# A mixed attention and expert kernel: the early tiles' order of work is rearranged

**Profile.** How to read it: one execution, slowest core, us unless ns; L and a number is a source line. 1 busy time by engine, 2 the same in 40 slices (tenths; PEclk the granted TensorE clock), 3 DMA queues, 4 the chain that set the end, 5 groups by cost and what they waited for, 6 DMA issues and landing times.

```text
span 557.9 us, 13264 instructions
## 1 busy us (share of the span) xinstructions
PE 492.6 (88%) x4385; PEld 308.2 (55%) x4385; DVE 402.7 (72%) x1437; ACT 339.6 (61%) x788; POOL 311.2 (56%) x466
## 2 busy tenths in 40 slices
PE   7999999878448888898889899999999999889996
PEld 4477677667324443453454455455544553577874
DVE  4777886469998787999876879778787894135325
ACT  7587664556105655566667568767665657657753
POOL 3421066637596998436219983869908336254540
PEclk9999999899757999999999999999999999999999
DMA  7998011737110000000000000010100001775506
GB/s 215 365 352 266 2 44 50 253 126 253 49 47 4 14 12 4 14 13 4 15 12 6 13 14 13 6 29 21 34 16 4 27 32 43 234 249 170 198 16 189
DMA packets 46004, 47.79 MB, mean 86 GB/s; under 512 B 8787, under 2 KB 37593, under 8 KB 45936
## 3 DMA queue, kind: packets, MB, share of 16 engines
q1 hardware_dynamic: 42928, 41.37, 23.6%
q0 software_dynamic: 3008, 5.58, 2.8%
HBM read 11.32 MB, written 19.48 MB: 55 GB/s over the span
## 4 chain that ended last, share of the span: by engine, by line
PE 60%; DVE 17%; issue 9%; POOL 5%; DMA 4%; ACT 3%; SPq 1%; DVEq 0%; POOLq 0%; ACTq 0%
PE BANK L1766 5%; PE BANK L1869 5%; PE BANK L1814 5%; PE BANK L1844 4%; PE BANK L1722 4%; PE BANK L1734 4%; PE BANK L1948 3%; PE BANK L1872 3%; POOL OH L695 3%; PE BANK L1875 2%; PE BANK L1819 2%; PE BANK L1749 2%; DVE M L1340 2%; DVE QST L1388 2%; PE BANK L1839 2%
## 5 line engine op out<-in xcount | busy, mean ns | idle before, releaser
L1029 ACT ACTIVATE PT<-BANK 128x256 f32<-128x256 f32 (+2 forms) x352 | 160.1, 489 | 106.4 <-PE BANK L1844 81.6
L695 POOL TENSOR_SCALAR OH<-IOTA,POS 128x128 bf16<-128x128 bf16 x240 | 139.8, 607 | 1.4 <-DVE POS L1356 1.0
L1383 DVE CUSTOM_DVE_ANT_0 XN_a<-BANK,BANDQ 128x256 f32<-128x256 f32 (+1 forms) x128 | 62.3, 487 | 26.1 <-PE BANK L1814 22.7
L1383 DVE CUSTOM_DVE_ANT_0 XN_c<-BANK,BANDQ 128x384 f32<-128x384 f32 (+1 forms) x128 | 62.3, 487 | 11.8 <-PE BANK L1814 10.6
L703 POOL TENSOR_TENSOR SUM<-NRM 128x128 f32<-128x128 f32 x16 | 7.3, 457 | 100.8 <-DVE NRM L1404 100.8
L1869 PE MATMUL BANK<-PT,V 128*32 128x256 f32 (+1 forms) x512 | 47.7, 444 | 2.0 <-ACT OS L1038 0.4
L1388 DVE TENSOR_REDUCE QST<-BANK 128x4 f16<-128x512 f32 x64 | 42.1, 690 | 8.8 <-PE BANK L1819 8.2
L724 POOL DMA_INDIRECT yt_late<-QKV,IDY x31 | 30.4, 980 | 27.4 <-DVE QKV L1257 22.7
L1766 PE MATMUL BANK<-XNT_ALL,W 128*128 128x512 f32 x96 | 45.5, 598 | 0.0
L902 ACT ACTIVATE PT<-BANK 128x512 f32<-128x512 f32 x48 | 28.0, 599 | 19.2 <-PE BANK L1766 18.9
L1839 PE MATMUL BANK<-BANDK,IDB 128*128 128x256 bf16 x128 | 35.2, 275 | 0.1
(11 more groups left out here) (366 smaller groups left out, 1292.3 us busy)
## 6 DMA issues: line engine op xcount, KB each, us to landing
xs_late<-W SPq DMA_DIRECT2D x1, 6984.0 KB, 38.9
xs_early<-W SPq DMA_DIRECT2D x1, 4680.0 KB, 18.6
KZB<-W SPq DMA_DIRECT2D x16, 256.0 KB, 2.4
KZC<-W SPq DMA_DIRECT2D x15, 256.0 KB, 2.3
PT<-W SPq DMA_DIRECT2D x11, 256.0 KB, 2.3
QKV<-xs_late SPq DMA_DIRECT2D x31, 72.0 KB, 2.2
W<-w SPq DMA_DIRECT2D x2, 1024.0 KB, 8.6
QKV<-xs_early SPq DMA_DIRECT2D x23, 72.0 KB, 2.0
```

The source lines that it names most:

```text
L695: last = nc.gpsimd.tensor_scalar(OH[g % 2][:, i, t, :], IOTA[:, :], POS[:, t, c:c + 1], None, ALU.is_equal)
L1029: nc.scalar.activation(PT[u % PT_RING][:, 0:w], P2_BANK[u % SCORE_RING][:, 0:w], ACT.Exp, scale=SCALE).then_inc(S["exp_done"], 1)
L1383: nc.vector.tensor_tensor_reduce(out=JUNK[v % 2][:, 0:n], in0=P1_BANK[v % SCORE_RING][:, 0:n], in1=BANDQ[:, off:off + n], scale=1.0, scala ...
```

**Timings so far.**

| | before |
|---|---|
| time, median of 3 | 558.71 us |
| profiled execution, time | 559.76 us |
| profiled execution, span | 557.9 us |
| mean granted TensorE clock | 0.969 |
| TensorE busy in the span | 492.6 us (88%) |
| VectorE busy | 402.7 us (72%) |
| ScalarE busy | 339.6 us (61%) |
| GpSimd busy | 311.2 us (56%) |

**Task.**

```python
# x: (4, 512, 128) f32; every stage is residual
x = x + haar_attention(layernorm(x))     # "a": QKV, 3-level Haar transform, products, back
x = x + ffn(layernorm(x))                # "g": 8 experts, top 2 of each row
x = x + attention_b(layernorm(x))        # "c", then local, top-k and global attention
x = x + ffn(layernorm(x))                # "t": the same experts again

def attention_b(x):                      # 16 heads of 8
    q, k, v = heads(x @ Wq.T + bq), heads(x @ Wk.T + bk), heads(x @ Wv.T + bv)
    local = softmax(q k^T * scale, banded to |i - j| <= 128) v
    top_idx = top_k((x @ Ws.T + bs).transpose, 512 * 0.25)       # 128 rows per head
    top  = softmax(q k[top_idx]^T * scale) v[top_idx]
    glob = softmax(q k[:64]^T * scale) v[:64]
    return ((local + top + glob) / 3) @ Wo.T + bo

def ffn(x):
    w = top-2 of softmax(x @ Wg), divided by their sum, 0 elsewhere
    return sum_e w[:, e] * (square(relu(x @ W1[e])) @ W2[e])
```

**Modification.** The constants place work beside pairs and tiles. Routes, row numbers and tables of the early wave move one pair ahead, with the gate's six parts in one pair instead of two; sequence 0's normalization, turn and QKV move one pair ahead. The turn of sequence 1 and the scores move in front of or into tile 0, its QKV to tiles 4 to 8, the rounds from tile 4 on to tile 2 on. The first part of values goes from GpSimd to ScalarE. The spread of group 0's keys is issued behind all tile loads. GpSimd's one-hot matrices of group 1 wait for VectorE's of group 0. For sequences 2 and 3 the fifth QKV use (values of the global rows) joins the fourth in one bank, and the later rounds lie at other units.

```diff
-MORE_ROUNDS = {(g, u) for g in range(1, 5) for u in (1, 4, 6, 9, 12, 15, 17, 20)}
+MORE_ROUNDS = {(g, u) for g in range(1, 5) for u in (1, 3, 5, 8, 11, 12, 15, 20)}
-GATE_SPREAD = ((0, 1, 2), (3, 4, 5))
+GATE_SPREAD = ((0, 1, 2, 3, 4, 5),)
-ROUTE_PAIR, SLOTS_PAIR = {7: 2, 10: 3}, {7: 2, 10: 3}
-TABLE_PAIR = {11: (0, 1), 12: (2,)}
+ROUTE_PAIR, SLOTS_PAIR = {6: 2, 9: 3}, {6: 2, 9: 3}
+TABLE_PAIR = {10: (0, 1), 11: (2,)}
-C_TILE, SCORES_TILE, QK_TILE = 2, 3, {5: 0, 6: 1}
-ROUNDS_TILE = {i: 1 + i % 2 for i in range(4, NT_EARLY)}
-VALUES_TILE = {6: 0, 9: 1, 12: 2, 15: 3}
-SPREAD_TILE = 11
+SCORES_TILE, QKV_TILE, QK_TILE, VALUE_TILE = 0, 4, {5: 0, 6: 1}, 2
+ROUNDS_TILE = {i: 1 + i % 2 for i in range(2, NT_EARLY)}
+VALUES_TILE = {6: 1, 10: 2, 14: 3}
-        (1, 7): ("qkv", 2, 0), (1, 11): ("qkv", 2, 1), (1, 16): ("qkv", 2, 2), (1, 18): ("qkv", 2, 3), (2, 7): ("qkv", 2, 4),
-        (2, 16): ("qkv", 3, 0), (3, 7): ("qkv", 3, 1), (3, 16): ("qkv", 3, 2), (4, 7): ("qkv", 3, 3), (4, 11): ("qkv", 3, 4)}
+        (1, 6): ("qkv", 2, 0), (1, 17): ("qkv", 2, 1), (2, 6): ("qkv", 2, 2), (2, 17): ("qkv", 2, 3),
+        (3, 6): ("qkv", 3, 0), (3, 17): ("qkv", 3, 1), (4, 6): ("qkv", 3, 2), (6, 7): ("qkv", 3, 3)}
...
+        def global_at(c):
+
+            return T if c < EARLY.first else T - 1
...
# SyncE, early tile loads
-                if n == SPREAD_TILE:
-
-                    sp.wait_ge(S["misc_free"], free("qk", 0) + 1)
-
-                    sp.wait_ge(S["heads_zero"], 3)
-                    spread(0, 0, KS0, KEYS_IN[0])
                 tile_load(EARLY, n, read[n % READ])
 
+            sp.wait_ge(S["misc_free"], free("qk", 0) + 1)
+
+            sp.wait_ge(S["heads_zero"], 3)
+            spread(0, 0, KS0, KEYS_IN[0])
             results(EARLY)
...
# GpSimd
-                    if b:
-
-                        pool.wait_ge(S["value_hi"], b)
-                    else:
-                        nc.gpsimd.tensor_copy(v32[:, :, :, 0:DH], v)
-                        link(nc.gpsimd.tensor_copy(v3[:, :, :, 0, :], v))
+                    pool.wait_ge(S["value_hi"], b + 1)
...
-            pool.wait_ge(S["sel_done"], 1)
+            pool.wait_ge(S["onehot_dve"], 1)
             onehot(1)
...
# ScalarE
+            c_turned(1)
             for i in range(NT_EARLY):
                 tile_step(EARLY, i)
-                if i == C_TILE:
-                    c_turned(1)
                 if i == SCORES_TILE:
                     scores_out(0)
+                if i == VALUE_TILE:
+                    value_first_parts(0)
...
                         if u == qk_at(g) + 1:
                             queries_qk(g + 2)
+                        elif u == qk_at(g) + 2:
+                            local_keys_qk(g + 2)
                         elif u == qk_at(g) + 4:
-                            local_keys_qk(g + 2)
-                        elif u == qk_at(g) + 6:
                             global_keys_qk(g + 2)
...
# VectorE
-                elif n == C_PAIR + 2:
+                elif n == C_PAIR + 1:
                     normalize("c", 0)
...
-                if i in (SCORES_TILE, SCORES_TILE + 1):
-                    for t in range(2 * (i - SCORES_TILE), 2 * (i - SCORES_TILE) + 2):
-                        c_add(1, t)
-                if i == SCORES_TILE + 2:
-                    c_add(1, T)
+                if QKV_TILE <= i < QKV_TILE + T + 1:
+                    c_add(1, i - QKV_TILE)
                 rounds(0, ROUNDS_TILE.get(i, 0))
...
# TensorE
+            c_turn(1)
             for i in range(NT_EARLY):
                 tile_step(EARLY, i)
-                if i == C_TILE:
-                    c_turn(1)
                 if i == SCORES_TILE:
                     pe.wait_ge(S["c_t_s"], PAIR)
                     pe.wait_ge(S["c_stored"], T + 1)
                     sel_scores(0)
...
-                if i == SCORES_TILE + 2:
-                    c_qkv(1, T)
+                if QKV_TILE <= i < QKV_TILE + T + 1:
+                    c_qkv(1, i - QKV_TILE)
```

More of the change, by code:

```diff
@@ L463, in c_bank, with global_column @@
             return ((BANK[7], BANK[6]), (BANK[6], BANK[5]))[c][t % 2] if c < EARLY.first else MISC
+        def global_at(c):
+            return T if c < EARLY.first else T - 1
+        def global_column(c):
+            return 0 if c < EARLY.first else 3 * D
         def stat_set(n, b):
@@ L647, in value_part @@
             def value_part(b, part):
-                v32, v3 = V32[b % 2], V3[b % 2]
+                v3 = V3[b % 2]
                 v = heads(QKV[:, seq(b), 2 * D:3 * D])
                 if part == 0:
-                    if b:
-                        pool.wait_ge(S["value_hi"], b)
-                    else:
-                        nc.gpsimd.tensor_copy(v32[:, :, :, 0:DH], v)
-                        link(nc.gpsimd.tensor_copy(v3[:, :, :, 0, :], v))
+                    pool.wait_ge(S["value_hi"], b + 1)
                 elif part == 1:
@@ L775, in _ @@
             rstd("c", 1)
+            value_part(0, 0)
             for n in range(NT_EARLY):
@@ L956, in tile_step, with stack_first_parts, value_first_parts @@
                     tile_copy(w, i + 3)
+            def stack_first_parts(b):
+                if b >= EARLY.first:
+                    act.wait_ge(S["misc_free"], free("qkv", b, T - 1) + 1)
+                else:
+                    act.wait_ge(S["c_stored"], (b + 1) * (T + 1))
+                q, k = heads(QKV[:, seq(b), 0:D]), heads(QKV[:, seq(b), D:2 * D])
+                nc.scalar.copy(QST[b % 2][:, :, :, 0:DH], q)
+                nc.scalar.copy(KST[b % 2][:, :, :, 0:DH], k)
+                nc.scalar.copy(QST[b % 2][:, :, :, DH:2 * DH], q)
+                nc.scalar.copy(KST[b % 2][:, :, :, 2 * DH:3 * DH], k).then_inc(S["stack_hi"], 1)
+            def value_first_parts(b):
+                if b >= 2:
+                    act.wait_ge(S["pv_done"], (b - 1) * GROUPS * ROWS)
+                elif b == 0:
+                    act.wait_ge(S["c_stored"], T + 1)
+                v = heads(QKV[:, seq(b), 2 * D:3 * D])
+                nc.scalar.copy(V32[b % 2][:, :, :, 0:DH], v)
+                nc.scalar.copy(V3[b % 2][:, :, :, 0, :], v).then_inc(S["value_hi"], 1)
             act.wait_ge(S["zero_ready"], 1)
@@ L994, in _ @@
                     zero_keys(*ZERO_PAIR[n])
-                if n == C_PAIR + 3:
+                if n == C_PAIR + 2:
                     c_turned(0)
@@ L1038, in outputs @@
                 nc.scalar.copy(OS[:, :], OUT_BANK[:, :]).then_inc(S["out_s"], 1)
[L1040 to L1059, removed]
             transposed_again(0)
@@ L1305, in c_add @@
                 if t < T:
[L1306 to L1309, removed]
+                    last = nc.vector.tensor_tensor(QKV[:, c * T + t, :], c_bank(c, t)[:, 0:3 * D], ROW[:, D:4 * D], ALU.add)
+                if t == global_at(c):
+                    lo = global_column(c)
+                    last = nc.vector.tensor_tensor(VG[64:128, c, :], c_bank(c, t)[64:128, lo:lo + D], ROW[64:128, 3 * D:4 * D], ALU.add)
+                last.then_inc(done, 1)
             def tail(b, k):
@@ L1444, in _ @@
                     stats("c", 0)
-                elif n == C_PAIR + 2:
+                elif n == C_PAIR + 1:
                     normalize("c", 0)
-                elif C_PAIR + 4 <= n < C_PAIR + 7:
-                    for t in range(2 * (n - C_PAIR - 4), min(2 * (n - C_PAIR - 3), T + 1)):
+                elif C_PAIR + 3 <= n < C_PAIR + 6:
+                    for t in range(2 * (n - C_PAIR - 3), min(2 * (n - C_PAIR - 2), T + 1)):
                         c_add(0, t)
@@ L1672, in c_qkv @@
                     last = mm(c_bank(c, t)[:, 0:3 * D], XNT_ALL[:, cols(c, t)], WQKV[:, :], start=True, stop=True)
-                else:
-                    last = mm(c_bank(c, T)[64:128, 0:D], XNT_ALL[:, c * L:c * L + N_GLOBAL], WQKV[:, 2 * D:3 * D],
+                if t == global_at(c):
+                    lo = global_column(c)
+                    last = mm(c_bank(c, t)[64:128, lo:lo + D], XNT_ALL[:, c * L:c * L + N_GLOBAL], WQKV[:, 2 * D:3 * D],
                               start=True, stop=True)
@@ L1986, in _ @@
                     sel_scores(0)
-                if i in (SCORES_TILE, SCORES_TILE + 1):
-                    for t in range(2 * (i - SCORES_TILE), 2 * (i - SCORES_TILE) + 2):
-                        c_qkv(1, t)
-                if i == SCORES_TILE + 2:
-                    c_qkv(1, T)
+                if QKV_TILE <= i < QKV_TILE + T + 1:
+                    c_qkv(1, i - QKV_TILE)
                 if i in QK_TILE:
```

**Outcome.** The kernel now needs 0.85% more time.

The changed kernel takes 563.05 us (median of 10 runs, 559.90 to 566.75). The kernel before took 558.19 us (10 runs, 557.03 to 560.36) beside it. The ratio is 1.0085, with a 95% interval of 1.0054 to 1.0116: it is slower, by about 4.9 us.

The account below looks back on a forecast made before the run. From about 99 to 161 us, VectorE (tile scalings, group 0's half-rounds) bounds until 150, then the mask leading to 6.91 us of one-hot marks. Mask 5 to 6 us earlier, the rest nothing: 558.7 - 5.5 = 553.2 us, range 550.2 to 556.8.

Parts of the forecast that it names:

- The first step that failed: Before the first tile: the earlier routes take away TensorE's 0.89 us wait at 99.39, but sequence 1's transpose eats it.
- The second step that failed: Group 0's choice on VectorE: scores ready near 109.5 instead of 114.5, so the mask starts 5 to 6 us earlier.
- Tile 0 about 1 us later: Front of the tiles: TensorE stands behind the second sequence's transpose, which puts tile 0 about 1 us later than before.
- About 34 us of work: VectorE from ready scores to the mask: 30 us of the old stretch and 4 us of QKV additions and tile scalings.
- little idle time: VectorE from ready scores to the mask: with the key spread's stall gone, little idle time is left to lose.
- The spread's stall: VectorE's 2.51 us standstill at 124.04, behind TensorE's 1.79 us weight-load wait held back by the key spread; claimed gone.
- The eight bank uses and the new round places are nothing, plus or minus 1 us: The eight bank uses and new round places were taken to change the time by nothing, plus or minus 1 us.
- The one way that the prediction named to the other side: Attention loop: new order of rounds and QKV uses stalls four groups by over 1.5 us each, giving 559.5 us; slower 0.05.

**Why the prediction was wrong.**

The forecast was 553.2 us, 5.5 us faster; the kernel took 563.05 us, 4.9 us slower than the 558.19 us before it. The miss of 9.9 us has two halves of about equal size: a loss in a stage that the sum had left out, and a gain that did not come.

**The main cause of the slowdown is the pair stage, ahead of the tiles.** The change moved routes, row numbers and tables one pair ahead, the gate's six parts into one pair, and sequence 0's normalization and QKV one pair ahead. With all of that put back and the rest of the change kept, the kernel took 558.29 us (ratio to the kernel before 0.9999, interval 0.9981 to 1.0017), so it accounts for about 4.8 of the 4.9 us. The trace agrees: from pair 6's down matmuls to the first tile's turn the stage took 44.65 us, against 39.69 before and 39.68 with it put back. Routes, tables and gate parts alone, put into the kernel before, cost 3.4 us.

**The first step that failed** said that the earlier routes take away TensorE's 0.89 us wait for the first tile's load, and put nothing for what they cost. It looked only at the end of the routes' chain and not at its start. TensorE runs its stream in order and meets the route matmuls right behind a pair's down matmuls, while VectorE first has that pair's sums and the gate to do. So it stood 2.57 and 2.07 us for masks, where before it had stood 0.69 us for the first and not at all for the second, and four matmuls behind the second wait ran at about half clock (3.56 us for 1.96). The routes hardly came sooner for it: the first scatter started at 70.56 instead of 71.22, and the last at 94.21 instead of 92.73. The 0.89 us wait did go, in a stage that had grown by 5.0 us.

**The second step that failed** said that earlier scores start the half-rounds, and so bring the mask, 5 to 6 us earlier. It took 114.57, the start of the first half-round before the change, for the time at which the scores were ready. They had been ready at 111.0; VectorE's stream held the half-round behind the scaling of tile 4. After the change it stands behind the scaling of tile 2, and TensorE delivers the first tiles later. The gain is missing even with the pair stage put back: counted from the first tile's turn, the first half-round came 2.2 us sooner and the mask 0.9 us sooner (49.26 us for 50.16).

**"Tile 0 about 1 us later" was mis-sized.** Counted from the first tile's turn, the first scaling came 2.1 us later: TensorE waited 2.70 us for the normalization of sequence 1 and then ran its turn ahead of tile 0's down matmuls, at a lower clock (0.60 from 110 to 114 us). It was 2.1 us with the pair stage put back too. Counted in absolute time it was 7.5 us in the changed kernel, because the pair stage came on top.

**"About 34 us of work" from the first half-round to the mask came near, at 35.7 us, but not with "little idle time".** VectorE was busy for 31.6 of them, and most of the rest is one new stall. The spread's stall did go. The new one, 2.72 us, took its place: the part of the values that moved to ScalarE was waited for in front of GpSimd's first scatter, so GpSimd stood 10.20 us and VectorE ran out of slots at tile 4. With the pair stage put back, moving that wait behind the sixth tile brought the mask 1.4 us sooner (145.99 for 147.37); the time was 557.45 us for 558.29, a difference that the runs' spread does not resolve.

**"The eight bank uses and the new round places are nothing, plus or minus 1 us" was right in its sum, though not in its parts.** From the first to the last copy of outputs the changed kernel's profiled execution took 283.0 us for 281.0, but four kernels with the same loop, their pair stage put back in whole or in part, took 280.1 to 281.5. Group 1 gained 4.5 us, since fewer QKV uses of the shared bank stand in it. Group 6 lost 3.0 us, about 1.6 in waits (the last QKV use waited behind a normalization that waits for GpSimd, and the transposes of the outputs waited 1.85 us for its bank) and the rest at a clock of 0.92. The earlier key copies on ScalarE made the value matmuls wait 8.7 us in all and lengthened the later groups by 1.6 us, but shortened the early ones by as much; with the copies put back the waits fell to 0.4 us and the time only by 0.5 us. No run tried the new places alone, so the parts are read from traces and not shown by an experiment.

**The one way that the prediction named to the other side**, stalls in the attention loop, gave 559.5 us; the time lay above that, and for another reason. The wait of GpSimd's one-hot matrices of group 1 for VectorE's was 0.48 us; what it is worth alone was not tried.

**What to carry to other kernels.**

To start a chain of work sooner, look at its first link: an engine that takes its stream in order pays at once for a consumer that it reaches before its producer is done, and what stands behind that consumer waits too. Read for each moved instruction when its inputs were ready in the old trace (here the second mask started at 77.50 and its route at 78.02; as a route that waits starts 0.3 us behind its mask, the slack was 0.2 us, and the route was moved by a whole pair, about 4 us), and move it no further than that, or move its producer first. Before counting on an earlier input, check that the old consumer really waited for it: the scores lay ready for 3.6 us before the first half-round read them. And a wait that is put in front of a ring of slots, such as GpSimd's in front of the first scatter, shows up some tiles later on the engine that fills the ring.

**What the runs showed of the hardware.**

TensorE's clock can fall after short waits. Idle pieces of 2.57 and 2.07 us in front of the two routes stood in the same places in three kernels: the changed one, the one with only its key copies put back, and the kernel before with the earlier routes. Behind the second, four matmuls took 3.56 us in the first of these, 1.96 in the second and 3.32 in the third, while in the second those behind the first idle piece took 2.50. So whether a wait of this size costs its clock differs between executions. It is not shown that this makes the changed kernel's runs spread over 6.9 us and those before over 3.3: the other two kernels with these waits spread over only 2.4 us (5 runs) and 2.9 us (6 runs).

A fall of the clock can also come without a new wait of that size. In the attention loop, between the copies of outputs of groups 3 and 4, the changed kernel and the one with its whole pair stage put back show the same waits in front of the same matmuls (0.64, 0.33, 0.82 and 0.42 us, for 0.63, 0.33, 0.83 and 0.42), and took 21.5 us at a granted clock of 0.92 and 19.9 us at 1.00. So two profiled executions can differ by 1.6 us in a group whose order of work is the same.

A VectorE instruction can be held for about as long as a GpSimd instruction beside it. The 16 one-hot marks, all of one form, span 6.91 us in the kernel before, but not evenly (the profile of their line; durations are minimum, median, maximum in ns):

```profile
L1506 DVE TENSOR_SCALAR OH<-IOTA,POS x16: 241/265/1284, 153.6 to 160.2; 128x128 bf16<-128x128 bf16 x16
```

Four of them take 1.25 to 1.28 us, about as long as each of GpSimd's four additions (1.26 to 1.30 us) that run beside them, and the others 0.24 to 0.34. With the pair stage put back three marks were long and all 16 took 5.82 us; with GpSimd's additions begun sooner four were, and they took 6.89. The Trainium skill ("SBUF — State Buffer", SBUF: two separate sides) says that GpSimd and VectorE, where VectorE's instruction is of a kind that uses the pair, share a pair of ports under an exclusive lock, held for the whole instruction; these durations agree, but no run shows that the marks are of that kind. So what GpSimd does beside a stage of VectorE can lengthen it, and starting GpSimd's additions sooner did so here.
